# Storing the output of the last three groups of token tiles in a fused four-block kernel

## What was changed

The stores of groups 8 and 9 are issued as soon as both have been added, which is within group 10. The stores of group 10 are no longer made for each image (two whole tiles of an image in one store, the text tile in another), but for each half and tile: one store takes one tile of the two images of the half. The first half's three stores wait for that half's add alone. Of the second half SyncE stores tiles 0 and 1, and ScalarE stores tile 2, the one with 32 tokens. The stores behind the last add are three instead of eight, and the number of stores that groups 8 to 10 make rises from eight to ten.

```diff
+        def store_last(eng, c, tiles):
+
+            eng.wait_ge(S("xh_added"), 2 * NG - 1 + c)
+            images = out.rearrange("(h c) n d -> c n h d", c=2)[c]
+            for t in tiles:
+                n0 = (TG * (NG - 1) + t) * P
+                n = min(P, L - n0)
+                eng.dma_start(images[n0:n0 + n], hid[0:n, :, TG * (NG - 1) + t, :].rearrange("p (h c) d -> p c h d", c=2)[:, c]).then_inc(S("out_done"), 16)
+
...
             first_s(s, "x")
             steps(s, step)
             evac_halves(s, U, NG - 1, 1)
+            store_last(s, 1, (2,))
...
-            store_out(8, NG)
-            for b in range(B):
-                sp.dma_start(out[b, (NT - 1) * P:L, :], hid[0:TXT, b, NT - 1, :]).then_inc(S("out_done"), 16)
-            sp.wait_ge(S("out_done"), 16 * 4 * B)
+            store_out(8, NG - 1)
+            store_last(sp, 0, (0, 1, 2))
+            store_last(sp, 1, (0, 1))
+            sp.wait_ge(S("out_done"), 16 * (3 * B + 6))
```

## What the kernel has to compute

```python
h = _L0_tok_ref(x, ...)                                   # (4, 4096, 64)
h = jnp.concatenate([h, _L0_txt_ref(x_txt, ...)], axis=1)  # (4, 4128, 64)
h = h + _L0_attn_ref(_layernorm(h), ...)
h = h + _L0_ffn_ref(_layernorm(h), ...)
h = h + _L1_attn_ref(_layernorm(h), ...)
h = h + _L1_ffn_ref(_layernorm(h), ...)   # 8 experts, two of them weighted per token
return h
```

## The kernel as it stood

| | before |
|---|---|
| median of 3 runs | 1097.06 us (1096.83 to 1097.7) |
| the profiled execution, its own time | 1097.73 us |
| its span | 1095.9 us |
| mean granted TensorE clock | 0.97 |
| PE busy | 968.8 us (88%) |
| DVE busy | 724.8 us (66%) |
| ACT busy | 441.9 us (40%) |
| chain of waits, DMA's share of the span | 1% |
| stores of groups 4 to 7, first issue | 1057.31 us |
| SyncE's wait for the last add before line 1607 | 16.8 us |
| stores, packets from 1086 to 1096 us | 4352, 1.08 MB |
| stores of 256 KB each, issue to landing | median 3.7 us |

### One profiled run, no edit

How to read it: one execution, slowest core, us unless ns; L and a number is a source line. 1 busy time by engine, 2 the same in 40 slices (tenths; PEclk the granted TensorE clock), 3 DMA queues, 4 the chain that set the end, 5 groups by cost and what they waited for, 6 DMA issues and landing times. The chain is left out here.

```text
span 1095.9 us, 18194 instructions
## 1 busy us (share of the span) xinstructions
PE 968.8 (88%) x7254; PEld 572.2 (52%) x7254; DVE 724.8 (66%) x1368; ACT 441.9 (40%) x645; POOL 252.6 (23%) x172
## 2 busy tenths in 40 slices
PE   3859956799999979999997799999959999999996
PEld 0313355477777744445453477777725545554552
DVE  2958787844445476666767388888757776767651
ACT  1010146233333344454454133223236666666663
POOL 1000044144443450000001143444312212221100
PEclk9989989899999999999999699999969999999999
DMA  6949030000000000000000000101055565685663
GB/s 141 216 101 216 19 91 0 2 3 1 1 1 1 1 29 1 1 2 1 1 1 0 1 30 30 30 16 30 1 117 118 120 138 129 140 194 129 147 139 84
DMA packets 39938, 66.32 MB, mean 61 GB/s; under 512 B 28304, under 2 KB 30448, under 8 KB 37936
## 3 DMA queue, kind: packets, MB, share of 16 engines
q1 hardware_dynamic: 39414, 64.59, 26.2%
q10 hardware_dynamic: 378, 0.52, 0.2%
q0 software_dynamic: 64, 0.07, 0.0%
HBM read 59.77 MB, written 5.36 MB: 59 GB/s over the span
## 5 line engine op out<-in xcount | busy, mean ns | idle before, releaser
L427 POOL TENSOR_TENSOR ln_rs<-ln_ve,nhalf 128x12 f32<-128x12 f32 x44 | 100.6, 2288 | 318.0 <-DVE ln_ve L384 219.0
L1367 ACT ACTIVATE hc<-ps 128x768 f32<-128x768 f32 x176 | 133.2, 809 | 86.9 <-PE ps L615 86.7
L615 PE MATMUL ps<-zc,gw1x 64*64 64x384 f32 x1408 | 133.1, 494 | 9.1 <-DVE zc L1088 9.1
L626 PE MATMUL ps<-hc,gw 64*64 64x384 f32 x1408 | 129.6, 484 | 0.0
L1088 DVE SCALAR_TENSOR_TENSOR zc<-ztm,cS 128x768 f32<-128x768 f32 x88 | 98.6, 1146 | 38.7 <-DMA cS<-router_weights 34.9
L1037 DVE TENSOR_TENSOR hc<-hact,ps 128x768 f32<-128x768 f32 x88 | 83.8, 953 | 56.0 <-PE ps L551 34.2
L890 DVE TENSOR_TENSOR zs<-sig,ps 128x768 f32<-128x768 f32 x44 | 41.9, 954 | 84.5 <-PE ps L325 67.7
L1333 ACT ACTIVATE hact<-ps,fb 128x768 f32<-128x768 f32 x88 | 74.5, 898 | 53.4 <-PE ps L541 53.4
L615 PEld LDWEIGHTS ps<-zc,gw1x 64*64 64x64 f32 x1408 | 51.3, 134 | 64.4 <-issue 61.8
L626 PEld LDWEIGHTS ps<-hc,gw 64*64 64x64 f32 x1408 | 52.8, 133 | 56.6 <-issue 52.2
L452 POOL TENSOR_TENSOR lnbuf<-hid,ln_mean 128x768 f32<-128x768 f32 x21 | 31.6, 1505 | 187.5 <-DVE ln_mean L440 187.3
(11 more groups left out here) (240 smaller groups left out, 1727.1 us busy)
## 6 DMA issues: line engine op xcount, KB each, us to landing
cS<-router_weights SPq DMA_DIRECT2D x88, 384.0 KB, 8.6
rowsA<-in_x_rows_dram SPq DMA_DIRECT2D x16, 528.0 KB, 14.8
rowsB<-in_x_rows_dram SPq DMA_DIRECT2D x8, 528.0 KB, 12.8
tabc<-in_tables_dram SPq DMA_DIRECT2D x11, 384.0 KB, 3.0
out_dram<-hid SPq DMA_DIRECT2D x8, 384.0 KB, 10.7
xch<-in_x_dram SPq DMA_DIRECT2D x4, 512.0 KB, 8.5
lnbuf<-in_x_dram SPq DMA_DIRECT2D x2, 1024.0 KB, 27.8
out_dram<-hid SPq DMA_DIRECT2D x4, 256.0 KB, 3.7
```

The source lines that it names most:

```text
L427: p.tensor_tensor(ln_rs[:, par], ln_ve[:, par], nhalf[:, :], ALU.pow).then_inc(S(ph + "rs_ready"), 1)
L615: mm = pe.matmul(ps[half[f], 2 * (u % 2) + h, 0:TW], gw1x[half[h], P * e + 64 * f:P * e + 64 * f + 64], zc[half[h], k, :], start=True, sto ...
L626: mm = pe.matmul(ps[half[h], ZX + r, 0:TW], gw2[half[r], e, :], hc[half[r], u % 4, h, :], start=(e == 0), stop=(e == 7), skip_group_check= ...
L1367: s.activation(hc[:, u % 4], ps[:, b:b + 2, 0:TW], ACT.Relu).then_inc(S("xh_act"), 1)
```

## A guess before measuring

It took the tail behind the last add to be bound by bytes and issues: 1088.1 + 0.7 + 2.0 = 1090.8, plus 0.7 gives 1091.5, 4.4 us less; 1097.06 - 4.4 = 1092.7 us, between 1091.3 and 1094.3.

## Timing with the edit

New time over old: 0.9955, so close to no change.

The changed kernel takes 1092.96 us (median of 7 runs, 1090.94 to 1095.78). The kernel before, run beside it, takes 1097.70 us (7 runs, 1096.71 to 1100.88). The medians differ by 4.7 us. The ratio is 0.9955 with a 95% interval of 0.9939 to 0.997, which is 4.9 us (3.3 to 6.7) faster.

The account below looks back on a forecast made before the run.

Parts of the forecast that it names:

- One reading: Behind the last add before the change: 7.8 us bound by moving 1.08 MB as well as by issuing eight stores.
- the price of an issue and the landing behind it: Behind the last add: SyncE's last store starts about 0.7 us later, at 1088.8 us, and lands after about 2.0 us.
- the gain forecast at 4.4 us: At the span's end: it moves from 1095.9 to 1091.5 us, 4.4 us less.
- The fixed end: After the last landing: the span ends about 0.7 us later, the same as in the kernel before.
- The way to the other side: In group 10: moved stores or ScalarE's wait and issue disturb it, or delay the last stores, over 6.6 us; slower: 0.01.
- its count of 4.4 us: Within group 10: the stores moved earlier need about 4.4 us at 213 GB/s and are out before 1088 us.
- the first issue on ScalarE's queue: Behind the last add: a slow first issue there could take back 1 to 2 us of the gain.

## Looking back

### Why the prediction was right

**The direction, the time and the place were right.** 1092.7 us was forecast, 1091.3 to 1094.3, and 1092.96 was measured. The argument was that nothing computes in the last 7.8 us, that groups 8 and 9 and half of group 10 can leave earlier, and that only three stores then stand behind the last add. The traces show it. Behind the last add 0.15 MB in three stores were left in place of 1.08 MB in eight, and the tail from the last add to the end of the span fell from 7.83 to 2.87 us, which is 4.96 us of a measured gain of 4.9 (ratio 0.9955, interval 0.9939 to 0.997).

**The main cause has two halves that need each other: fewer bytes and a shorter row of issues behind the last add.** Before, 1.08 MB were moved behind the last add with the DMA engines 0.96 busy at 212 GB/s: the bytes bound. With groups 8 and 9 moved into group 10 alone, 0.295 MB were left, but the tail fell only to 5.64 us, and the DMA engines were 0.34 busy. There, eight issues of 0.47 us in a row on SyncE bound. With the stores by halves and on two queues alone, the tail fell only to 6.44 us, as 0.93 MB still had to pass at 215 GB/s. Together they gave 2.87 us. One after the other, in one order of the steps (the difference of two tails holds to about 0.1 us):

- groups 8 and 9 stored within group 10: 7.83 - 5.64 = 2.19 us;
- three stores on two queues instead of eight on one, with the bytes the same: 5.64 - 3.56 = 2.08 us, of which splitting the eight over two queues brought 1.57 and joining them into three the other 0.51;
- half of group 10 stored 9 us earlier: 3.56 - 2.87 = 0.69 us.

The shares depend on the order: with the halves and the two queues already there, moving groups 8 and 9 is worth 6.44 - 2.87 = 3.57 us. In the whole change the second queue is worth only 0.3 to 0.4 us: with all stores on SyncE the tail was 3.25 us.

**One reading was half right.** The prediction said that the tail of before is bound by moving 1.08 MB as well as by issuing eight stores. The bytes bound it: 1.08 MB at 212 GB/s are 5.1 us, and the eight issues are only 3.77 us where little stands in the queue. The issues came to bind when the bytes had gone, and the prediction did not say how much each part brings.

**The step that was mis-sized is the price of an issue and the landing behind it.** The prediction put the second store of SyncE 0.7 us behind the last add and let it land 2.0 us later. Both are rows of the kernel before: 0.75 us for each issue on average, 2.0 us to land. Measured were 0.4 us to the start of the second and 1.7 us to land. Both prices of before held the backlog of the queue, and the 2.0 us were a median of 8 KB stores where 64 KB were to land. The four text stores of 8 KB took 3.09 us to issue behind the full queue, and 1.86 us when it had drained; their landing fell from a median of 2.0 to 1.5 us. The forecast tail was 1091.5 - 1088.1 = 3.4 us, 0.5 us too long, and the gain forecast at 4.4 us came out at 4.9. That the forecast time came within 0.3 us is in part luck: the kernel before measured 1097.70 us beside it, 0.64 us above the 1097.06 that the forecast started from, which made the forecast too low, while the gain put too small made it too high.

**The fixed end was right.** 0.7 us from the last landing to the end of the span were taken over from the kernel before. After the change the last store starts 0.4 us behind the add and lands 1.7 us later, which leaves 0.7 of the 2.87 us. With the last half's stores left out, the kernel ended 0.77 us after its last add.

**The way to the other side did not happen.** The fear was that the moved stores disturb group 10 or queue up in front of the last ones. From 1071 to 1078 us the DMA engines went from 0.39 to 0.97 busy, TensorE stayed busy for all of it, and 14.73 us lie between the ends of the add that closes group 9 and the last add, against 14.72 before. The moved stores did stand behind the end of those of groups 4 to 7, which the prediction left out of its count of 4.4 us; it cost nothing, as from 1082 to 1088 us the queue was empty. Nor was the first issue on ScalarE's queue slow, for which 1 to 2 us had been feared without a row behind it: it took 0.41 us, against 0.37 to 0.47 on SyncE, and its store landed 1.9 us after it, before the last one of SyncE.

**Two statements of the Trainium skill bear on this.** In "DMA: Bandwidth & Descriptors", section "Issuing engines are not separate DMA queues", it says that starting transfers on several engines "will only save the time on the sequencer it takes to initiate the DMA, which is usually small relative to the DMA itself". The first part agrees: with groups 8 and 9 moved, the eight stores of group 10 split between two engines gained 1.57 us, by shortening one engine's row of issues. The second does not hold for this tail as a whole, though one issue is small beside one landing (0.47 and 1.5 to 1.7 us): on one engine the row of eight issues is 3.77 us of a tail of 5.64. The same page's "Rules for kernel authors" advises joining many small transfers, as those under 64 KB are mostly overhead. The run with one store for each tile agrees: the same bytes in three stores instead of eight, on two queues both times, saved 0.51 us. So does the landing of an 8 KB store with the queue empty, 1.5 us, beside 1.7 us for one of 64 KB.

### What to carry to other kernels

At the end of a kernel, write down two rows behind the last arithmetic, the bytes that are still to be moved and the issues that one engine still has to make. In these traces the tail was about the slower row and a fixed part (1.5 to 1.7 us for the last store to land, 0.7 us to the end), so shortening one of the rows stopped paying when the other one bound. Store what is ready earlier, join small stores into one that spans several images, and split a long row of issues over two queues: that brought 1.57 us for eight stores, but only 0.3 to 0.4 for three. An issue time read from a stretch where the queue is full is a wait and not a price; take the price from a stretch where the DMA engines are idle.

### What the runs showed of the hardware

- Issuing a store took 0.37 to 0.51 us whether it held 8, 64 or 128 KB, as long as little stood in the queue (four of 8 KB in 1.86 us, two of 64 KB in 0.89, two of 128 KB in 0.92). Behind a full queue the same stores took up to 1.17 us.
- With an idle queue the first data moved about 0.8 to 1.0 us after the issue began, and an 8 KB store landed after 1.5 us; no store of any of these tails landed sooner. From the last landing to the end of the span it took 0.7 us.
- Stores of `hid`, which write 256 bytes in one piece (the 64 float32 of a token), moved at 212 to 218 GB/s with the DMA engines 0.96 to 0.98 busy, in three kernels. No run varied the size of the pieces.
